# A fused non-local block and attention: order and grain of the first input loads, constants issued later, two fp32 products ahead of the rest

**Profiler page.** One profiled execution on the slowest core, in us unless ns is written; L12 is line 12 of the kernel. 1 busy time (PEld: TensorE's weight loads), 2 busy tenths in 40 slices (PEclk: granted clock), 3 DMA queues, 4 the chain that ended last, 5 costly groups with the idle time before them and its releaser, 6 DMA issues.

```text
span 197.0 us, 2894 instructions; the slowest of 8 cores (193.9 to 197.0 us)
## 1 busy us (share of the span) xinstructions
PE 176.5 (90%) x1072; PEld 150.2 (76%) x1072; DVE 134.9 (68%) x219; ACT 108.6 (55%) x195; POOL 28.2 (14%) x58
## 2 busy tenths in 40 slices
PE   0779999999999999999999999978989699699972
PEld 0779999999999899998868578645667477488851
DVE  1165496468757887795466979886879895856542
ACT  5245472557446924944445963778958659345210
POOL 1000000000000000000200460002414424326300
PEclk9969999999999999999999999996579999999999
DMA  5999999999999990000000170000000015015113
GB/s 131 276 305 328 322 349 314 322 287 311 319 299 324 316 290 35 3 0 0 0 3 20 33 213 0 0 5 2 2 0 0 0 53 163 0 53 160 53 53 106
DMA packets 10941, 26.86 MB, mean 136 GB/s; under 512 B 1200, under 2 KB 2352, under 8 KB 10928
## 3 DMA queue, kind: packets, MB, share of 16 engines
q1 hardware_dynamic: 10928, 26.68, 42.8%
HBM read 24.32 MB, written 2.10 MB: 134 GB/s over the span
## 4 chain that ended last, share of the span: by engine, by line
PE 65%; DVE 11%; ACT 9%; DMA 6%; SPq 4%; issue 3%; ACTq 0%; DVEq 0%
PE psum L583 9%; PE psum L585 9%; PE psum L584 9%; PE psum L603 7%; DMA in_ring<-in_xT 6%; PE psum L604 5%; PE psum L605 5%; ACT psum L512 4%; PE psum L810 3%; PE psum L606 3%; PE psum L842 3%; SPq L299 2%; PE psum L634 2%; PE psum L639 2%; DVE xT L1008 2%
## 5 line engine op out<-in xcount | busy, mean ns | idle before, releaser
L603 PE MATMUL psum<-xT 128*128 128x258 f32 x128 | 45.0, 352 | 8.1 <-DVE xT L1005 4.9
L1008 DVE TENSOR_TENSOR xT<-in_ring,xT 128x1024 fp32r<-128x1024 f32 x31 | 37.5, 1223 | 17.9 <-ACT xT L432 17.8
L432 ACT CAST xT<-in_ring 128x1024 fp32r<-128x1024 f32 x31 | 32.3, 1051 | 12.0 <-DMA in_ring<-in_xT 12.0
L604 PE MATMUL psum<-xT 128*128 128x258 f32 x128 | 37.4, 292 | 0.0
L605 PE MATMUL psum<-xT 128*128 128x258 f32 x128 | 37.3, 291 | 0.0
L603 PEld LDWEIGHTS psum<-xT 128*128 128x128 f32 x128 | 25.4, 198 | 8.8 <-issue 4.9
L606 PE MATMUL psum<-xT 128*128 128x130 f32 x128 | 29.5, 230 | 0.0
L372 POOL TENSOR_SCALAR pT<-expT 128x1024 fp32r<-128x1024 f32 x16 | 19.0, 1190 | 49.2 <-ACT expT L531 49.2
L604 PEld LDWEIGHTS psum<-xT 128*128 128x128 f32 x128 | 25.7, 200 | 0.1
L605 PEld LDWEIGHTS psum<-xT 128*128 128x128 f32 x128 | 25.4, 198 | 0.0
L606 PEld LDWEIGHTS psum<-xT 128*128 128x128 f32 x128 | 25.3, 198 | 0.0
(11 more groups left out here) (184 smaller groups left out, 315.1 us busy)
## 6 DMA issues: line engine op xcount, KB each, us to landing
in_ring<-in_xT SPq DMA_DIRECT2D x31, 512.0 KB, 11.5
xl<-in_x SPq DMA_DIRECT2D x8, 512.0 KB, 12.2
xadd<-in_x SPq DMA_DIRECT2D x4, 512.0 KB, 5.0
out_y<-ostage SPq DMA_DIRECT2D x8, 256.0 KB, 2.6
in_ring<-in_xT SPq DMA_DIRECT2D x2, 256.0 KB, 2.9
wgtT<-in_wgtT SPq DMA_DIRECT2D x1, 256.0 KB, 9.6
theta<-theta SPq DMA_DIRECT2D x4, 64.0 KB, 2.0
w1T<-in_w1T SPq DMA_DIRECT2D x1, 192.0 KB, 9.2
```

What stands on the lines that cost most here:

```text
L432: nc.scalar.copy(xT_hi(n), xt_in[:, n % XRING]).then_inc(tr_hi, 1)
L603: nc.tensor.matmul(gram_bank(b, GRAM_C)[:, 0:SYMW], own[:, 0:P], own[:, 0:SYMW], start=first, stop=last)
L604: nc.tensor.matmul(gram_bank(b, GRAM_A)[:, 0:SYMW], low[:, 0:P], own[:, 0:SYMW], start=first, stop=False)
L1008: tt(xT_lo(n), xt_in[:, n % XRING], xT_hi(n), ALU.subtract).then_inc(tr_lo, 1)
```

**Old kernel.**

| what | before |
|---|---|
| time, median of 3 | 198.46 us |
| time of the profiled execution | 198.99 us |
| its span, slowest core (core 4) | 197.0 us |
| spans of cores 0 to 7 | 195.8, 194.7, 196.9, 193.9, 197.0, 193.9, 195.9, 195.6 us |
| mean granted TensorE clock, cores 0 to 7 | 0.991, 0.991, 0.964, 1.000, 0.963, 1.000, 0.987, 0.991 |
| TensorE busy, core 4 | 176.5 us (90%) |
| VectorE busy | 134.9 us (68%) |
| ScalarE busy | 108.6 us (55%) |
| shares of the chain that ended last | TensorE 65%, VectorE 11%, ScalarE 9%, DMA 6% |

**Task.**

```python
# layer 0
theta_x, phi_x, g_x = theta_w x + theta_b, phi_w x + phi_b, g_w x + g_b     # per image, 128 channels
y  = (theta_x @ phi_x / n) @ g_x
wy = w_w y + w_b
x1 = (wy - mean(wy)) * rsqrt(var(wy) + 1e-5) * gamma + beta + x             # mean, var over images and pixels
# layer 1
theta = theta_w x1 + theta_b;  phi, g = maxpool2(phi_w x1 + phi_b), maxpool2(g_w x1 + g_b)
out = gamma * (out_w (g @ softmax(theta @ phi)) + out_b) + x1
```

**Modification.** Chunk 1, as chunk 0 before, is loaded, rounded and split in two halves. The loads of chunks 2 to 5 are each issued after chunk n - 2 has landed. The six early constants are issued behind chunks 6 to 11 in place of chunks 2 to 7, and TensorE waits for all six ahead of the first SYM stage. GpSimd fills e_s (256 KB of scratch) with ones, and TensorE multiplies it by itself twice (128 x 128 by 128 x 512, fp32) ahead of the first chunk, into bank 0, which is written anew later.

```diff
@@ -40,7 +40,10 @@
 XTR = 6
 X_LOADS = {20: 0, 22: 1, 24: 2, 26: 3, 27: 4, 28: 5, 30: 6, 31: 7}
 X_SPLITS = {19: (0,), 21: (1,), 23: (2,), 27: (3,), 29: (4,), 30: (5,), 31: (6, 7)}
-EARLY_CONSTS_FROM, LATE_CONSTS_FROM = 2, 16
+EARLY_CONSTS_FROM, LATE_CONSTS_FROM = 6, 16
+HALVED = 2
+PACED = 6
+WARM = 2
 FIRST_STAGE, STAGE_STEP = 1, 1
 LEAD = 2
 OWN_Y_EARLY = {30: 0, 31: 1}
@@ -167,7 +170,8 @@
             return psum[:, B_STEP] if m == 0 else psum[:, B_STEP + 1]
 
         xin = [sem(f"xin{i}") for i in range(XRING)]
-        xin_first = [sem(f"xin_first{h}") for h in range(2)]
+        xin_first = [[sem(f"xin_first{n}_{h}") for h in range(2)] for n in range(HALVED)]
+        warm_set = sem("warm_set")
         consts, consts_late = sem("consts"), sem("consts_late")
         tr_hi, tr_lo = sem("tr_hi"), sem("tr_lo")
         ones_set, signs_set, biases_set = sem("ones_set"), sem("signs_set"), sem("biases_set")
@@ -211,7 +215,19 @@
 
         def chunk_in(n):
 
-            return 16 * (n // XRING + (n % XRING > 0))
+            return 16 * (n // XRING + (n % XRING >= HALVED))
+
+        def wait_chunk(engine, n):
+
+            if n < HALVED:
+                for h in range(2):
+                    engine.wait_ge(xin_first[n][h], 16)
+            else:
+                engine.wait_ge(xin[n % XRING], chunk_in(n))
+
+        def split_through(n):
+
+            return n + 1 + min(n + 1, HALVED)
 
         def half(h):
             return slice(h * TL // 2, (h + 1) * TL // 2)
@@ -290,11 +306,14 @@
                 b, c = divmod(n, NC)
                 if n >= XRING:
 
-                    sp.wait_ge(tr_lo, n - XRING + 2)
-                if n == 0:
+                    sp.wait_ge(tr_lo, split_through(n - XRING))
+                elif 2 <= n < PACED:
+
+                    wait_chunk(sp, n - 2)
+                if n < HALVED:
 
                     for h in range(2):
-                        sp.dma_start(xt_in[:, 0, half(h)], xT_v[0, 0][:, half(h)]).then_inc(xin_first[h], 16)
+                        sp.dma_start(xt_in[:, n, half(h)], xT_v[0, n][:, half(h)]).then_inc(xin_first[n][h], 16)
                 else:
                     sp.dma_start(xt_in[:, n % XRING], xT_v[b, c]).then_inc(xin[n % XRING], 16)
                 if 0 <= n - EARLY_CONSTS_FROM < len(early_consts):
@@ -330,6 +349,7 @@
         @block.gpsimd
         def _(pool):
             nc.gpsimd.memset(xT_t[:, :, :, C:C + 2].bitcast(F32), 1.0).then_inc(ones_set, 1)
+            nc.gpsimd.memset(e_s[:], 1.0).then_inc(warm_set, 1)
             nc.gpsimd.memset(smc(S_EPS), BN_EPS)
             for i, sign in enumerate(SIGNS):
                 nc.gpsimd.memset(signs[:, i:i + 1], sign)
@@ -346,7 +366,7 @@
                 nc.gpsimd.tensor_tensor(z_s[:, DV:DV + NX], st_s[:, DV:DV + NX], theta_bias[:], ALU.add).then_inc(z_cols, 1)
 
             pool.wait_ge(gram_mm, NP)
-            pool.wait_ge(tr_lo, NP + 1)
+            pool.wait_ge(tr_lo, split_through(NP - 1))
             pool.wait_ge(z_cols, B)
 
             nc.gpsimd.memset(phi4[3 * D:3 * D + 2].bitcast(F32), 1.0).then_inc(one_rows, 1)
@@ -420,10 +440,10 @@
                 nc.scalar.copy(xs(p)[:, 0], xl(p)).then_inc(xs_hi, 1)
 
             for n in range(NP):
-                if n == 0:
+                if n < HALVED:
                     for h in range(2):
-                        act.wait_ge(xin_first[h], 16)
-                        nc.scalar.copy(xT_hi(0)[:, half(h)], xt_in[:, 0, half(h)]).then_inc(tr_hi, 1)
+                        act.wait_ge(xin_first[n][h], 16)
+                        nc.scalar.copy(xT_hi(n)[:, half(h)], xt_in[:, n, half(h)]).then_inc(tr_hi, 1)
                     continue
                 act.wait_ge(xin[n % XRING], chunk_in(n))
                 if n >= XTR:
@@ -587,16 +607,16 @@
             def gram(n):
 
                 b, c = divmod(n, NC)
-                if n > 0:
-                    pe.wait_ge(tr_lo, n + 2)
-                else:
+                if n >= HALVED:
+                    pe.wait_ge(tr_lo, split_through(n))
+                elif n == 0:
                     pe.wait_ge(ones_set, 1)
                 if c == 0 and b >= 2:
 
                     pe.wait_ge(gram_ev, b - 1)
                 for t in range(TL):
-                    if n == 0 and t % (TL // 2) == 0:
-                        pe.wait_ge(tr_lo, t // (TL // 2) + 1)
+                    if n < HALVED and t % (TL // 2) == 0:
+                        pe.wait_ge(tr_lo, 2 * n + t // (TL // 2) + 1)
                     first, last = c == 0 and t == 0, c == NC - 1 and t == TL - 1
                     own = xT_t[:, n % XTR, t]
                     low = own[:, C + 2:XW]
@@ -610,6 +630,8 @@
                 if stage == SYM:
 
                     pe.wait_ge(gram_hl, b + 1)
+                    if b == 0:
+                        pe.wait_ge(consts, 16 * len(early_consts))
                     if b >= 1:
 
                         pe.wait_ge(mid_ev, DVE_RESULTS * b)
@@ -682,6 +704,10 @@
                 for k in range(KT):
                     ins = split_product(own_bank(t), vt_hi[:, k], vt_lo[:, k], xs(t)[:, 0, k], xs(t)[:, 1, k], k == 0, k == KT - 1)
                 ins.then_inc(vx_mm, 1)
+
+            pe.wait_ge(warm_set, 1)
+            for _ in range(WARM):
+                nc.tensor.matmul(psum[:, 0], e_s[:, 0, 0:P], e_s[:].rearrange("p k n -> p (k n)"), start=True, stop=True)
 
             for n in range(NP):
                 gram(n)
@@ -999,12 +1025,12 @@
 
             for n in range(NP):
                 b, c = divmod(n, NC)
-                if n == 0:
+                if n < HALVED:
                     for h in range(2):
-                        dve.wait_ge(tr_hi, h + 1)
-                        tt(xT_lo(0)[:, half(h)], xt_in[:, 0, half(h)], xT_hi(0)[:, half(h)], ALU.subtract).then_inc(tr_lo, 1)
+                        dve.wait_ge(tr_hi, 2 * n + h + 1)
+                        tt(xT_lo(n)[:, half(h)], xt_in[:, n, half(h)], xT_hi(n)[:, half(h)], ALU.subtract).then_inc(tr_lo, 1)
                     continue
-                dve.wait_ge(tr_hi, n + 2)
+                dve.wait_ge(tr_hi, split_through(n))
                 tt(xT_lo(n), xt_in[:, n % XRING], xT_hi(n), ALU.subtract).then_inc(tr_lo, 1)
                 if b >= 1 and c == FIRST_STAGE:
                     gram_sum(b - 1)
```

**Effect.** Slower: a run takes 1.3% more time than it did.

The changed kernel takes 201.31 us (median of 4 runs, 200.65 to 204.59), against 198.3 us of the kernel before in the same sessions: a ratio of 1.0132, 95% interval 1.0103 to 1.0161. It is slower by some 2.6 us by that ratio, where 196.7 us was forecast. The forecast range ended at 198.3. The ratio goes by fast runs alone, without the run of 204.59 us, which fell into a slower state that some executions of any kernel show.

A forecast was written before the change was run, and what follows sets the result against it. TensorE was taken to bound the kernel, with loads bounding TensorE in the first 28 us. Core 4's first SYM stage was to start 30.16 - 28.4, or 1.7 us, earlier, giving 196.7 us, between 195.2 and 198.3.

The forecast's parts named there:

- TensorE bounds the kernel, but in its first 28 us the loads bound TensorE, and all behind the first SYM stage moves with it: Whole kernel: loads hold TensorE up early, so what counts is how much sooner SYM starts than 30.16 us on core 4.
- The first 10 us should be no worse: Start of the loads: a mean of 204 GB/s should hold with chunks 0 and 1 alone on the queue.
- Chunk 7 was to come about 3 us earlier: Loads: chunk 7 about 3 us earlier, and chunk 9 done near 27 instead of 30 us; not all kept.
- Chunk 1 should be ready when chunk 0 is done: Early chunks on TensorE: chunk 1 ready in time, where core 4 before started it after 2.32 us idle.
- The products on ones end about when the first chunk is ready: TensorE ahead of chunk 0: the products should end about then, so that chunk 0 runs at the higher clock.
- 0.6 MB of constants less in front of chunk 7, some 1.8 us: Load queue: about 0.6 MB of constants leaves the front of chunk 7, some 1.8 us at 328 GB/s.
- SYM can hardly start before 28.1 to 28.7: First SYM stage: waits for six constants, the last issued behind chunk 11; TensorE idles a microsecond or more.
- The way to the other side: Paced loads empty the queue, last constant lands after 31 us, clock drops: about 200 us; slower by over 0.5% had 0.08.
- The clock, the other half of that sentence: TensorE, idle from late loads, gets the lower clock for some microseconds, as on core 4 after its early wait.
- The sum: Gain at core 4's first SYM stage: 30.16 - 28.4, or 1.7 us.
- the second part of the forecast: First SYM stage waits for all six constants, so not all of chunk 7's 3 us is kept.

**Why the prediction was wrong.**

The main cause of the outcome is the pacing of chunks 2 to 5. It kept only two loads of 512 KB under way, the two that the slowest core hung on took 5.50 and 4.79 us from issue to landing, and the rate from 5 to 15 us fell from 288 to 209 GB/s on the slowest core. So the chunks came later, and with them the first SYM stage (the first of the small stages on the Gram matrix, after chunk 9). With the pacing taken away and all else kept, the kernel took 197.17 us, a ratio of 0.9916 to the kernel before, against 201.31 us and 1.0132. With the pacing put alone into the kernel before, it took 200.3 us, a ratio of 1.0077.

Point by point:

- **"TensorE bounds the kernel, but in its first 28 us the loads bound TensorE, and all behind the first SYM stage moves with it": right.** On the slowest core SYM moved from 29.9 to 32.2 us, and from there to the end both kernels took 167.1 us. Over seven variants time and SYM start moved together within 0.5 us.
- **"The first 10 us should be no worse": the step that failed.** The forecast gave the pacing no price at all. It took the mean of 204 GB/s in the first 10 us of the kernel before for what the queue could give there, and counted on the next load to flow as soon as the one before it was in. But a paced load is issued only after the load two places ahead has landed. On the slowest core the first 10 us gave 171 GB/s in the changed kernel. The kernel before had issued seven chunks by 9 us, and from 5 us on it moved 277 GB/s and more. Two loads of 0.524 MB in 4.8 us make 218 GB/s. From 5 to 25 us the slowest core moved 1.36 MB less than that of the kernel before, and as much less than that of the kernel without pacing. At some 320 GB/s this is 4.3 us of loading; against the kernel without pacing SYM came 4.0 us later. Chunk 7 was to come about 3 us earlier; its cast began at 21.84 us before, at 23.02 in the changed kernel and at 18.95 in the slowest core with the pacing taken away. So the estimate was good for the change without its pacing.
- **"Chunk 1 should be ready when chunk 0 is done": missed, at small cost.** On the slowest core TensorE still waited 1.10 us for the first half of chunk 1 (before: 2.32 us for the whole). Its cast began at 7.72 us, that of the whole chunk before at 8.53. From 4 to 6 us the loads ran at only 114 GB/s on that core. The halves with the products on ones, without the pacing and the late constants, gave a ratio of 0.9986, which can't be told from no change.
- **"The products on ones end about when the first chunk is ready": right, but not that chunk 0 then runs at the higher clock.** They ended at 5.16 us, yet the products of chunk 0 took 420 ns until 6.98 us and about 290 after. Chunk 0 was done after 3.1 us in place of 3.6, and TensorE then waited for chunk 1. The changed kernel without these products took 201.55 us, no difference that can be measured.
- **"0.6 MB of constants less in front of chunk 7, some 1.8 us": right in mechanism, a little large.** Without pacing, moving the constants behind chunks 6 to 11 brought SYM from 29.3 to 27.95 us, 1.35 us, and the ratio to the kernel before from 0.9986 to 0.9916, or 1.4 us.
- **"SYM can hardly start before 28.1 to 28.7": nearly right.** Without pacing six of the eight cores started it between 27.2 and 28.2 us, and on four of them in the same tenth of a microsecond in which the last constant set GpSimd free.
- **The way to the other side** named the right thing, the queue empty between paced loads and a last constant after 31 us. The 200 us given for it were near. The clock, the other half of that sentence, is not needed for the loss: on the slowest core the granted clock was 1.00 from 5 to 30 us. It fell to 0.66 to 0.68 for 5 us on four other cores (0, 1, 4 and 5), where the kernel before had two such cores; what it cost them was not isolated, but SYM came 2.15 us later also over the cores that kept 1.00. What was wrong was to hold this way for unlikely. The sum had no term for the time from issue to landing, though the page before showed 2.9 us for a load of 256 KB (median of the two first loads), of which at 320 GB/s only 0.8 us is transfer.

What that term would have made of the sum is an estimate: 2.1 us of delay and 1.6 us of a load's own transfer are 3.7 us, so two loads under way give at most 283 GB/s. That is no more than the full queue gave in this stretch (288), so the pacing had nothing to win and no room left; but it would have forecast hardly any loss either. The loss comes from loads that took longer than that, 5.50 and 4.79 us. What makes up the rest was not isolated; a slow stretch from 4 to 6 us (114 GB/s) falls into the first of them.

The wait of SYM for the constants, the second part of the forecast, is real but small: in the changed kernel it ended last on all eight cores, yet by 0.96 us at most. With the constants put back behind chunks 2 to 7 and the pacing kept the kernel took 201.14 us, no gain that can be measured, because the chunks were no earlier: the cast of chunk 9 began at a median of 27.7 us there and at 27.4 in the changed kernel.

The Trainium skill, page "DMA: Bandwidth & Descriptors", section "Anatomy of one DMA — SWDGE (gpsimd) path", gives a fixed cost of about 2.0 us for each DMA, most of it the receipt after the last byte; it is stated for DMAs issued by GpSimd. The trace, with SyncE issuing, agrees in size: 2.9 us for 256 KB less 0.8 us of transfer leaves 2.1 us. The same section says that the DMA engines wait for no semaphore and that any wait is held by the engine that issues. The trace agrees: chunks 6 and 7 and the first constant, which have nothing to wait for, stood behind the paced ones, and the first constant went out at 13.74 us.

**What to carry to other kernels.**

A load that is issued when another lands pays the delay from issue to landing each time; where the loads are what the kernel waits for, the bytes under way must be at least the full rate times that delay, here 300 GB/s x 4.8 us = 1.4 MB, close to three loads of 512 KB. This is a lower bound and no recipe, because the delay is not a constant. With three loads under way the two that the slowest core hung on took 6.38 and 4.95 us, and it got 238 GB/s. That kernel was level with the one before (ratio 1.0013), still some 2 us behind the one that issues all loads at once (0.9916). Order a queue by what is put into it first, not by holding it back: without pacing, moving 0.6 MB of constants behind later chunks brought 1.35 us at the first stage, and the pacing beside it cost 4.0. When a change bundles several things, give each a term of its own in the sum, and for a wait on a landing that term is never zero.

**What the runs showed of the hardware.**

The granted clock of the profile reads 1.00 in the first 10 us, while products of 128x258 take 420 ns there and 280 later; in those first microseconds the length of a product tells more than the column. Products on ones of 3.78 us right ahead of the first chunk did not bring the shorter products at once: on core 7 of the changed kernel they came at about 7 us.

How long a single wait was did not decide whether the granted clock fell after it. It did after 2.80 us on core 7 of the kernel without pacing (0.63 and 0.68 from 10 to 20 us), after 2.32 us on core 4 of the kernel before (0.68 from 10 to 15 us), and in the changed kernel after 2.47 us on core 5 (0.68), 1.84 us on core 1 (0.66), 1.83 us on core 4 (0.66) and 1.59 us on core 0 (0.66), each for a stretch of 5 us. It stayed at 1.00 after 2.39 us on core 5 of the kernel without pacing, and in the changed kernel after 2.07 us on core 5 and after six waits of 0.53 to 1.62 us on core 7.

From 4 to 6 us the loads were slow, and slower where chunk 1 is loaded in halves. The medians of the eight cores are 207 GB/s in the kernel before (131 to 249) and 174 with the pacing alone (104 to 248), both with chunk 1 whole. They are 104 to 132 in the six kernels with halves, paced or not. What holds the loads there was not tried.

The time from issue to landing of a 512 KB load was longer with more of them queued: 4.79 and 5.50 us with two under way in the changed kernel, a median of 11.1 us over the chunk loads of the first 40 us of the kernel before, which keeps the queue full.
